# Attention of a fused attention and mixture-of-experts kernel: head loads reordered, and the work around each pair of heads placed by a table

## The chip, the cores and the metric

One core of a Trainium2 chip runs the whole program. The metric is device time in microseconds (us). Five engines work side by side, each through its own queue in order: TensorE (PE in the profile; PEld is its weight load), VectorE (DVE), ScalarE (ACT), GpSimd (POOL) and the sync engine (SP), which only issues DMAs. An engine that waits on a semaphore holds up everything behind it in its own queue.

## The reference

A block of 2 x 1024 tokens of width 256 attends to 154 context rows with 16 heads of width 16; then a gate sends each token to 2 of 8 experts.

```python
x = x + jnp.tanh(g_xattn[0]) * attention(layernorm(x), ctx, ctx, mask, Wq, bq, Wk, bk, Wv, bv, Wo, bo)
x = x + jnp.tanh(g_ffn[0]) * moe(layernorm(x), Wg, W1, b1, W2, b2)

def attention(q, k, v, mask, ...):            # 16 heads of 16
    qh, kh, vh = proj(q, Wq, bq), proj(k, Wk, bk), proj(v, Wv, bv)
    scores = einsum('bhqd,bhkd->bhqk', qh, kh) / sqrt(16)
    attn = softmax(where(mask == 0, -1e9, scores))
    return einsum('bhqk,bhkd->bhqd', attn, vh) -> [2, 1024, 256] @ Wo.T + bo

def moe(x, ...):                              # 8 experts, 2 per token, 538 slots each
    probs = softmax(xf @ Wg); topv, topi = top_k(probs, 2); gates = topv / topv.sum()
    # each token's row goes to the next free slot of its expert, in order of tokens
    h = gelu(expert_in @ W1 + b1); y = h @ W2 + b2
    out[token] += gate * y[slot]
```

## The kernel before

**Stages.** First a head: loads, the projection of the keys of both batches, the queries of the first chunk. Then attention over four chunks of 512 tokens (`NCH` = 4), each of eight pairs of heads (`PAIRS` = 8); below, pair n is pair n mod 8 of chunk n // 8, from 0 to 31. Then, from the last chunk's rows on, eight experts (from `turn_rows(0, 0)` to the end). The experts read rows that GpSimd has scattered to `expert_rows` in DRAM by indirect DMA, and SP loads them only when the scatters of all four chunks have landed.

**A pair of heads.** TensorE makes the scores (`scores`, six matmuls on three banks, L1072 and L1073: the mask, then keys against queries). ScalarE takes their exponentials (`exps`, three, L549). VectorE makes the low halves of them (`lows`, L686, 103 x 1536), so that TensorE can multiply with bfloat16 halves; `values` (24 small matmuls, L1088 and L1089) gives the output, which ScalarE copies out (`pv_out`). Exponentials and low halves lie in two buffers, used in turn.

**The shift.** A softmax needs each row's maximum ahead of the exponentials. For the chunk after the current one TensorE makes the scores a second time by rows (`score_rows`, L1033 and L1035, 32 tiles per chunk, two banks), and VectorE takes a maximum of each (`maxes`, L728). `m_halves` (VectorE), `shift_rows` (TensorE) and `m_rows` (ScalarE) turn the maxima into rows of the next chunk's queries; a DMA (`m_spread`) copies them to the other pairs. For chunk 0 this is done ahead of everything (`first_score_rows`, `first_maxes`, L719).

**Queries.** `norm_x` (VectorE, with a power on GpSimd between, L427), `transposes` (TensorE, L1011), `queries` (L1017), `q_high` (ScalarE) and `q_low` (VectorE, L711) make the next chunk's queries; SP writes them to DRAM and reads them back in another order (`q_bounce`). Row tiles wait for that.

**After a chunk.** A chain of steps over four engines: `attend` (VectorE), transposes (TensorE), output projection (L1017), `residual`, `norm_x2` (VectorE, with the power on GpSimd), transposes, gate logits (TensorE, L1017), `choose`, `place` (VectorE, some 16 tiny instructions each) and `dispatch` (GpSimd, 8 indirect DMAs, L453). `add_bias` (GpSimd, L435) prepares the residual.

**Order.** It is written out by hand, per engine. In pair j of a chunk: queries for the next chunk at j = 0 and 1, all 32 row tiles at j = 3 to 6 (eight a pair, two between each quarter of `values` of pair j - 1), the chain after the previous chunk at fixed j (`post`: attend 0, transposes 1, projection and residual 2, transposes 4, logits 5, choose 6, place 7). `values` of a pair run one pair behind its scores.

The small results of TensorE share two banks in turn, in the order of the list of `misc_turns`; a step begins only when the step two places ahead of it in that list has been read (`begin`, `released`).

## Time and profile before

| what | us |
|---|---|
| median of 3 runs (lowest, highest) | 542.91 (542.15, 543.58) |
| the profiled execution, by its own time | 544.45 |
| its span, first to last instruction | 542.6 |
| first row tile starts | 38.77 |
| first low halves start (pair 0) | 60.49 |
| last chunk's `attend` starts | 259.77 |
| experts start | 308.4 |

The profiled execution is 1.85 us longer than its span, and 1.5 us longer than the median. Over the span TensorE is busy 77%, VectorE 63%, ScalarE 29%, GpSimd 28%; the mean granted TensorE clock is 0.87 of full speed.

### The profile page before, as it was taken

The page shows a single profiled execution, that of the slowest core. Times are in us where ns is not written, and L with a number is a line of the kernel's source. Part 1 is how long each engine was busy: PE and PEld are TensorE (multiplying, and loading weights), DVE is VectorE, ACT ScalarE, POOL GpSimd, SP SyncE. Part 2 cuts the span into 40 slices and gives each one's busy share as a digit, 9 for nine tenths or more (in the row PEclk, how much of TensorE's full clock was granted, in tenths as well). Part 3 has the DMA queues.
Part 4 walks back from the last instruction along what each step waited for, and adds up shares of the span by engine and source line. Part 5 has one row for each costly group of instructions (what it writes and reads, how often), then busy time and mean ns, then how long its engine had stood idle before and what let it go on. Part 6 is the DMA issues. An engine that isn't in the chain of part 4 may idle for free.

```text
span 542.6 us, 8670 instructions
## 1 busy us (share of the span) xinstructions
PE 416.1 (77%) x3336; PEld 323.8 (60%) x3336; DVE 339.7 (63%) x810; ACT 156.1 (29%) x337; POOL 152.5 (28%) x124
## 2 busy tenths in 40 slices
PE   3318979797956796976640199999999999999890
PEld 1104645464634564665530179898989898979790
DVE  3538789877686787866446048485848484848420
ACT  1100523542334333544110151414141415050500
POOL 6240001301117200520504103334434343434342
PEclk9858889898877997788565589999999999999996
DMA  8990146225722500220211311818282718161221
GB/s 233 231 244 15 30 126 221 77 74 147 239 64 72 138 1 1 68 69 1 80 39 49 112 42 15 211 24 216 32 211 28 215 22 218 19 178 21 26 26 17
DMA packets 46227, 52.21 MB, mean 96 GB/s; under 512 B 11304, under 2 KB 42494, under 8 KB 45848
## 3 DMA queue, kind: packets, MB, share of 16 engines
q1 hardware_dynamic: 26288, 28.69, 18.7%
q0 software_dynamic: 14528, 16.77, 14.7%
q10 hardware_dynamic: 5376, 6.27, 3.8%
q8 instruction: 23, 0.38, 0.3%
q14 instruction: 12, 0.10, 0.1%
HBM read 37.57 MB, written 18.20 MB: 103 GB/s over the span
## 4 chain that ended last, share of the span: by engine, by line
PE 56%; DVE 14%; POOL 8%; DMA 8%; issue 7%; ACT 2%; SPq 1%; ACTq 1%; POOLq 1%; DVEq 0%
PE ps L1222 9%; PE ps L1223 8%; PE ps L1242 7%; PE ps L1244 7%; PE ps L1243 6%; POOL expert_rows L453 6%; PE ps L1033 4%; DVE pl L686 4%; PE ps L1017 4%; PE ps L1035 3%; DMA qs<-q_high 2%; DMA k_low<-khl 2%; PE ps L1072 2%; PE ps L1011 2%; PE ps L1073 2%
## 5 line engine op out<-in xcount | busy, mean ns | idle before, releaser
L1244 PE MATMUL ps<-w,p 128*108 128x256 bf16 (+1 forms) x320 | 88.1, 275 | 0.0
L646 ACT ACTIVATE x<-ps,b1c 128x270 f32<-128x270 f32 x112 | 48.3, 482 | 128.7 <-PE ps L1222 128.7
L1242 PE MATMUL ps<-w,x 128*108 128x256 bf16 (+1 forms) x280 | 77.3, 276 | 1.8 <-DVE p L686 1.7
L1243 PE MATMUL ps<-qs,x 128*108 128x256 bf16 (+1 forms) x280 | 75.7, 270 | 0.0
L686 DVE TENSOR_TENSOR p<-x 128x538 bf16<-128x538 f32 x56 | 40.3, 720 | 48.1 <-ACT x L646 48.1
L1222 PE MATMUL ps<-ks,w 128*128 128x270 bf16 x256 | 67.9, 284 | 1.9 <-DVE ks L686 1.9
L1223 PE MATMUL ps<-ks,w 128*128 128x268 bf16 x256 | 67.0, 284 | 0.0
L1033 PE MATMUL ps<-mq,idb 128*128 128x308 bf16 x128 | 42.7, 338 | 29.1 <-DMA qs<-q_high 27.9
L686 DVE TENSOR_TENSOR pl<-p 103x1536 bf16<-103x1536 f32 x32 | 56.8, 1777 | 10.7 <-ACT p L549 10.7
L500 POOL DMA_INDIRECT out_y<-ou,idt x20 | 40.4, 2018 | 80.9 <-DVE ou L972 62.1
L453 POOL DMA_INDIRECT expert_rows<-xs,dsti x32 | 33.9, 1060 | 95.4 <-DVE xs L830 87.0
L500 POOL DMA_INDIRECT out_y<-xs,idt x20 | 40.1, 2005 | 71.5 <-DVE xs L972 63.7
L549 ACT ACTIVATE p<-ps 103x512 f32<-103x512 f32 x96 | 51.9, 600 | 12.1 <-PE ps L1073 10.9
L728 DVE TENSOR_REDUCE nm<-ps 128x2 f32<-128x308 f32 x96 | 42.0, 474 | 15.1 <-PE ps L1035 10.8
L686 DVE TENSOR_TENSOR qs<-w 128x256 bf16<-128x256 f32 x128 | 45.1, 415 | 0.0
L1033 PEld LDWEIGHTS ps<-mq,idb 128*128 128x128 bf16 x128 | 13.5, 106 | 50.7 <-issue 20.2
L1072 PE MATMUL ps<-mt,idb 103*103 103x512 bf16 x96 | 42.7, 444 | 0.0
L1073 PE MATMUL ps<-qs,ks 128*103 128x512 bf16 x96 | 42.1, 438 | 0.0
L1035 PE MATMUL ps<-ks,qs 96*128 96x308 bf16 x128 | 41.6, 330 | 0.0
L1244 PEld LDWEIGHTS ps<-w,p 128*108 128x108 bf16 (+1 forms) x320 | 40.3, 126 | 0.0
L1088 PE MATMUL ps<-vs,p 103*128 103x66 bf16 x384 | 37.1, 206 | 3.4 <-ACT ou L558 1.7
L1242 PEld LDWEIGHTS ps<-w,x 128*108 128x108 bf16 (+1 forms) x280 | 35.8, 128 | 3.5 <-DVE p L686 3.0
(138 smaller groups left out, 769.3 us busy)
## 6 DMA issues: line engine op xcount, KB each, us to landing
w<-in_W SPq DMA_DIRECT2D x12, 1024.0 KB, 7.1
expert_rows<-in_empty POOLq DMA_DIRECT2D x8, 546.4 KB, 4.8
w<-in_W ACTq DMA_DIRECT2D x4, 1024.0 KB, 7.6
mti<-expert_rows SPq DMA_DIRECT2D x8, 438.8 KB
qs<-q_high SPq DMA_DIRECT2D x8, 256.0 KB, 5.0
out_y<-x SPq DMA_DIRECT2D x4, 512.0 KB, 4.2
x<-in_x SPq DMA_DIRECT2D x3, 512.0 KB, 8.5
mti<-in_maskT POOLq DMA_DIRECT2D x1, 1344.0 KB, 16.7
```

Source lines behind the costliest of these rows:

```text
L453: pool.indirect_dma_start(out=rows, out_offset=bass.IndirectOffsetOnAxis(ap=dsti[:, k, t:t + 1].bitcast(U32), axis=0), in_=xs[:, c % 2, i, ...
L500: pool.indirect_dma_start(out=a["out"], out_offset=bass.IndirectOffsetOnAxis(ap=idt[0:n, e % 2, t:t + 1].bitcast(U32), axis=0), in_=yb[e % ...
L686: return dve.tensor_tensor(eng_out, full_, hi(full_), ALU.subtract)
L1033: pe.matmul(o.rearrange("p (h k) -> p h k", h=2), idb[:], mq[:, qt:qt + 1, :].to_broadcast([P, 2, KEYS]), start=True, stop=False)
L1035: return pe.matmul(o, qs[0:96, c % 2, j, i * P:(i + 1) * P], ks[0:96, b, j, 0:2 * KEYS], start=False, stop=True)
L1072: pe.matmul(o, idb[0:ROWS, 0:ROWS], mt[:, t, q0:q0 + QC], start=True, stop=False)
L1073: pe.matmul(o, ks[:, b, j, t * ROWS:(t + 1) * ROWS], qs[:, c % 2, j, :], start=False, stop=True).then_inc(sc_full[t], 1)
L1222: ma = pe.matmul(ps[:, H_BANK[b0], 0:CA], l, r[:, 0:CA], start=(n == 0), stop=(n == 5))
L1223: mb = pe.matmul(ps[:, H_BANK[b1], 0:CB], l, r[:, CA:CAP], start=(n == 0), stop=(n == 5))
L1242: pe.matmul(o, hh, wh, start=(m == 0), stop=False)
L1243: pe.matmul(o, hh, wl, start=False, stop=False)
L1244: mm = pe.matmul(o, hlo, wh, start=False, stop=(m == HM - 1))
```

## The change

**Head.** `maskT` (1344 KB) isn't loaded any more: TensorE turns the mask by transposes (`mask_columns`), ScalarE copies it out. GpSimd's small loads come behind its first work; `b2B` (1024 KB) and the token chunks 1 to 3, `wo` and `shift_sel` are loaded after the reads of the first queries have been issued or have landed. The reads of the keys are split: three from SP, three from GpSimd. The values' projection for batch 0 (`own_values(0)`) moves ahead of the first row tiles; `norm_x(1)` moves behind them.

**Attention.** Every step has a pair number of its own, in tables; each engine loops over the pairs and looks up what is due. `values` run two pairs behind, with three buffers (the third lies in what the experts use later for their rows). The queries of chunk c + 2 are made in chunk c (transposes at pair 5, projection at pair 6), those of chunk 1 at pairs 0 and 1. Row tiles are 0, 3, 3, 5, 9, 4, 8, 0 over the eight pairs of chunks 1 and 2, and 0, 0, 0, 7, 8, 8, 9, 0 in chunk 0. The chain after a chunk starts two pairs later and reaches into the chunk after the next (`EARLY`), except after chunk 2, where it must end within chunk 3 (`QUICK`). The experts are as before.

```diff
+STEPS = ("attend", "at", "wo", "resid", "xs", "x2t", "lg", "choose", "pos", "gate", "place")
+EARLY = dict(zip(STEPS, (2, 3, 4, 5, 6, 6, 7, 8, 9, 9, 10)))
+QUICK = dict(zip(STEPS, (2, 2, 3, 4, 5, 5, 6, 6, 7, 7, 7)))
+ROW_TILES = {0: (0, 0, 0, 7, 8, 8, 9, 0), 1: (0, 3, 3, 5, 9, 4, 8, 0), 2: (0, 3, 3, 5, 9, 4, 8, 0)}
+def due(step, c, j):
+    n = c * PAIRS + j
+    return [k for k in range(NCH - 1) if (k + 1) * PAIRS + (QUICK if k == NCH - 2 else EARLY)[step] == n]
+def fetch(step, c, j):
+    at = {"xt": (0, 5), "q": (1, 6), "xstat": (None, 3), "xn": (None, 4)}[step]
+    out = [1] if c == 0 and j == at[0] else []
+    if j == at[1] and c + 2 < NCH:
+        out.append(c + 2)
+    return out
...
+        def read_keys(q, par):
+            q.wait_ge(s_kout, 32)
+            q.wait_ge(s_zero, 2)
+            for g in range(3):
...
+            m_spread(0)
+            write_queries(1)
+            read_queries(1)
             for c in range(NCH):
-                if c + 1 < NCH:
-                    q_bounce(c + 1)
                 if c >= 1:
                     x2_out(c - 1)
+                if c + 2 < NCH:
+                    write_queries(c + 2)
                 if c + 1 < NCH:
                     m_spread(c + 1)
+                if c + 2 < NCH:
+                    read_queries(c + 2)
...
-            pool.dma_start(mti[0:MROWS], a["maskT"]).then_inc(s_maskt, 16)
...
+            read_keys(pool, 1)
             late_constants(pool)
             rsqrt(1, ve, rstd, s_ve, s_rstd)
+            pool.wait_ge(s_qin, 48)
             pool.dma_start(b2B[:], bcast(a["b2"], P)).then_inc(s_b2, 16)
...
+                    maxes(c + 1, row_tiles(c, j))
+                    if j == PAIRS - 1 and c + 1 < NCH:
                         m_halves(c + 1)
+                    lows(c * PAIRS + j)
+                    for k in due("attend", c, j):
+                        attend(k)
+                    for k in due("choose", c, j):
+                        choose(k)
+                    for k in fetch("q", c, j):
+                        q_low(k)
+                    for k in fetch("xstat", c, j):
+                        x_spread(k)
...
                     scores(c, j)
+                    for k in fetch("xt", c, j):
+                        pe.wait_ge(s_xn, QT * (k + 1))
+                        transposes("xt", k, lambda i, h: xn[:, i, h * P:(h + 1) * P])
+                    for k in fetch("q", c, j):
+                        queries(k)
...
+                    for r, g in enumerate(tiles):
+                        if g == 0:
                             pe.wait_ge(s_qin, 48 * (c + 2))
+                        score_row(c + 1, g)
+                        ready = (r + 1) * QT // len(tiles)
+                        if n >= 2 and ready > done:
+                            values(n - 2, range(done, ready))
+                            done = ready
```

At the head of a pair, ahead of `maxes`, VectorE's new loop also has `x_normed`, `x2_normed`, `residual` with `x2_spread`, and `place`; behind a pair's row tiles TensorE's has, in this order, `turn_heads`, `project_out`, `turn_tokens`, `gate_logits` and `positions`.

**Where it moves instructions.** First TensorE between the first chunk's queries and the first row tile (`s_qin`: the queries have landed). Before:

```order
L1017 MATMUL ps<-xt,wq 128x512 [waits s_xt,s_wq]
L1017 MATMUL ps<-xt,wq 128x512
L1017 MATMUL ps<-xt,wq 128x512 [waits s_xt]
L1017 MATMUL ps<-xt,wq 128x512
L1033 MATMUL ps<-mq,idb 128x308 [waits s_kin,s_qin,s_setup]
```

After:

```order
L1074 MATMUL ps<-xt,wq 128x512 [waits s_kl]
L1074 MATMUL ps<-xt,wq 128x512
L1195 MATMUL ps<-wv,ctxT 103x256 [waits s_ql,s_wv]
...
L1195 MATMUL ps<-wv,ctxT 103x256 [waits s_vf]
L1195 MATMUL ps<-wv,ctxT 103x256
L1122 MATMUL ps<-idb,mq 103x128 [waits s_vf,s_mq,s_idb]
...
L1122 MATMUL ps<-idb,mq 103x128 [waits s_mt]
L1122 MATMUL ps<-idb,mq 103x128 x3
L1090 MATMUL ps<-mq,idb 128x308 [waits s_kin1,s_kin0,s_qin]
```

The values' projection (L1195) and the turned mask (L1122) now stand between the two.

Second, the end of chunk 1. VectorE after the change, from the last row maximum of pair 14 (L779) on; L730 is low halves, L762 `q_low`, L793 and L794 `m_halves`, L844 the start of `choose`:

```order
L779 TENSOR_REDUCE nm<-ps 128x2 [waits mx_full1]
L730 TENSOR_TENSOR xgbuf<-xgbuf 103x1536 [waits sc_free2,sc_free1,sc_free0]
L762 SCALAR_TENSOR_TENSOR qhl<-ps,small,qhl 128x512 [waits s_qh] x2
L793 CAST mp<-nm 128x4x16 [waits s_m0,mx_free1,mx_free0]
L794 TENSOR_TENSOR mp<-nm,mp 128x4x16 [waits s_dve]
L730 TENSOR_TENSOR pl<-p32 103x1536 [waits sc_free2,sc_free1,sc_free0] x2
L844 TENSOR_REDUCE l12<-lg 128x4 [waits s_lg]
```

TensorE after the change, behind the value products of that pair (`s_ql`: `q_low` is done):

```order
L1151 MATMUL ps<-vs,pl 128x66
L1068 MATMUL ps<-idf,xs 128x128 [waits s_ql,s_xs]
L1068 MATMUL ps<-idf,xs 128x128 x3
L1068 MATMUL ps<-idf,xs 128x128 [waits s_ql]
L1068 MATMUL ps<-idf,xs 128x128 x3
L1134 MATMUL ps<-mt,idb 103x512 [waits sc_free0]
```

The same transposes before the change:

```order
L1011 MATMUL ps<-idf,xs 128x128 [waits s_x2,s_xs]
L1011 MATMUL ps<-idf,xs 128x128 x3
L1011 MATMUL ps<-idf,xs 128x128 [waits s_x2]
L1011 MATMUL ps<-idf,xs 128x128 x3
```

`q_low` now stands behind the last row maxima of a chunk, and the transposes of the tokens, which waited for the residual, wait for it.

Third, VectorE in chunk 3 around `attend` of chunk 2. Before (`attend` is L756 to L761, low halves L686, residual L772):

```order
L830 COPY xs<-s 128x4 [waits s_dve]
L756 RECIPROCAL rd<-ou 128x64 [waits misc_full0,pv_free]
L759 TENSOR_TENSOR at<-ou 128x32x16 x2
L761 TENSOR_TENSOR at<-at,rd 128x1024 [waits s_dve]
L686 TENSOR_TENSOR pl<-p 103x1536 [waits sc_free2,sc_free1,sc_free0] x3
L772 SCALAR_TENSOR_TENSOR x<-ps,small,x 128x512 [waits s_x2out,s_xb,misc_full0]
```

After (`attend` L806 to L811, low halves L730, residual L822):

```order
L885 COPY xs<-s12 128x4 [waits s_dve]
L730 TENSOR_TENSOR xgbuf<-xgbuf 103x1536 [waits sc_free2,sc_free1,sc_free0]
L806 RECIPROCAL rd<-ou 128x64 [waits misc_full0,pv_free]
L809 TENSOR_TENSOR at<-ou 128x32x16 x2
L811 TENSOR_TENSOR at<-at,rd 128x1024 [waits s_dve]
L730 TENSOR_TENSOR pl<-p32 103x1536 [waits sc_free2,sc_free1,sc_free0]
L822 SCALAR_TENSOR_TENSOR x2<-ps,small,x 128x512 [waits s_x2out,s_xb,misc_full0]
```

`attend` of chunk 2 moved behind the low halves of pair 26, and one pair's low halves stand between it and the residual where three stood.

## Rows read from the trace of the kernel before

**Rows 1.** Busy windows: window, length, PE, PEld, DVE, ACT, POOL, clock, DMA, GB/s.
```profile
0.00:40.00 40.00, 10.45 (x29) 5.55 (x30) 16.11 (x37) 4.98 (x8) 17.88 (x27) 0.80 0.98 234
60.49:109.14 48.65, 40.26 (x342) 24.13 (x341) 41.40 (x85) 20.43 (x40) 7.11 (x9) 0.93 0.39 122
109.14:168.60 59.46, 46.49 (x372) 30.01 (x371) 45.81 (x109) 20.58 (x41) 10.62 (x13) 0.84 0.41 127
168.60:225.02 56.42, 46.80 (x368) 29.88 (x367) 42.44 (x96) 20.58 (x41) 11.04 (x12) 0.83 0.19 50
225.02:259.77 34.75, 26.42 (x283) 20.55 (x281) 23.82 (x56) 16.95 (x35) 8.45 (x8) 0.84 0.13 43
259.77:308.40 48.63, 13.45 (x50) 11.11 (x51) 18.66 (x68) 2.79 (x6) 16.98 (x17) 0.57 0.22 75
308.40:542.60 234.20, 213.66 (x1808) 191.51 (x1808) 134.17 (x328) 67.09 (x161) 80.47 (x40) 0.96 0.40 89
```

**Rows 2.** Chain of waits, 0 to 62 us: start, length, what.
```profile
14.99 10.77 DMA k_low<-khl
...
31.20 7.47 DMA qs<-q_high
...
44.09 8.58 DVE nm L719 x12
...
52.92 0.24 DVE mp L743
```

**Rows 3.** DMA issues of the first 60 us: KB each, us to landing.
```profile
mti<-in_maskT POOLq DMA_DIRECT2D x1, 1344.0 KB, 16.7
```

**Rows 4.** Timeline: start, length, engine, line, operation; in brackets idle before, releaser.
```profile
38.77 0.42 PE L1033 MATMUL ps<-mq,idb 128*128 128x308 bf16 x1 [18.99 <-DMA qs<-q_high]
...
66.40 0.37 SPq L353 DMA_DIRECT2D q_high<-qhl  x1
...
75.25 0.44 PE L1033 MATMUL ps<-mq,idb 128*128 128x308 bf16 x1 [3.67 <-DMA qs<-q_high]
...
87.54 3.89 DVE L728 TENSOR_REDUCE nm<-ps 128x2 f32<-128x308 f32 x8
91.35 1.75 DVE L686 TENSOR_TENSOR pl<-p 103x1536 bf16<-103x1536 f32 x1
```

**Rows 5.** VectorE's windows around single steps: window, length, busy (count), clock, DMA, GB/s.
```profile
53.90:60.49 6.59, 5.11 (x21) 0.74 0.21 39
67.96:73.40 5.44, 5.12 (x23) 1.00 0.74 179
152.23:155.93 3.70, 3.15 (x20) 1.00 0.00 0
157.92:160.63 2.71, 2.33 (x16) 0.50 0.47 85
160.54:162.57 2.03, 1.96 (x10) 0.50 0.00 0
165.75:168.65 2.90, 2.87 (x6) 0.50 0.26 92
```

**Rows 6.** Chain of waits over the span: start, length, what (TensorE's steps).
```profile
59.25 0.87 PE ps L1011 x8
61.43 3.45 PE ps L1017 x8
...
106.63 0.43 PE ps L1072
...
116.90 3.47 PE ps L1017 x16
```

**Rows 7.** Timeline again: gate logits, a wait behind them, and steps beside `add_bias`.
```profile
25.12 4.11 DVE L699 TENSOR_SCALAR xn<-x,mv,rstd 128x256 f32<-128x256 f32 x4 [1.20 <-POOL rstd L427]
...
109.14 2.27 DVE L686 TENSOR_TENSOR pl<-p 103x1536 bf16<-103x1536 f32 x1
...
141.53 2.04 PE L1017 MATMUL ps<-wgf,att 128*128 128x8 f32 x16
...
146.75 3.90 DVE L728 TENSOR_REDUCE nm<-ps 128x2 f32<-128x308 f32 x8 [3.06 <-PE ps L1035]
```

543 lines of the change are left out of this document (283 added, 260 removed).

## The prediction

> **What bounds the kernel now.** I read the span by windows first [rows 1], cut at the low halves of pairs 0, 8, 16, 24 and at the last `attend`. The experts take 234.2 us of the 542.6 and the change doesn't touch them. The 48.6 us between the last `attend` and the experts are one chain of short steps with TensorE at a mean clock of 0.57; its order is kept, and I cost the change at nothing there: GpSimd now has six of chunk 2's eight scatters ahead of the tail's power, but `place(2)` comes a pair earlier, so they are done before the power is wanted, 14 us into the tail.
>
> In the four attention windows (48.65 + 59.46 + 56.42 + 34.75 = 199.3 us) VectorE is busy 41.4 + 45.8 + 42.4 + 23.8 = 153.5 us, more than any other engine can claim as a bound: TensorE's 160 us include stretches at half clock (means 0.83 to 0.93). So VectorE is the bound wherever it isn't left waiting, and it waits or stands in small gaps for 46 us. In the steady place the reader sees it: eight row maxima in 3.89 us, then low halves, with nothing between [rows 4]. The row maxima and low halves of a pair take 0.487 x 8 + 1.67 = 5.5 us there.
>
> Ahead of that stands the head: TensorE idles 19 us until the first row tile at 38.77 [rows 4]. Its chain is the write of the keys (10.8 us) and the read of the queries (7.5 us) [rows 2] on DMA engines that are 98% busy [rows 1]. That is contention: the same round trip of the queries in chunk 0, written at 66.40, lets the row tiles start at 75.25, 8.9 us for both legs [rows 4].
>
> **The head.** Removed from in front of the first tile: the mask's transpose, 1344 KB [rows 3], and, moved behind the reads, `b2B`, three token chunks, `wo` and `shift_sel`: about 4 MB of the 9.4 MB that 40 us at 234 GB/s move [rows 1]. What is left, some 5 MB, would take 21 us at that rate, so the chain sets the time. The keys are ready about 1 us later than the 14.6 us of before, since the tokens' transposes go first (0.87 us) [rows 6]; say 16. Their write: 3 to 4 us instead of 10.8, to 20. Three issues instead of six at 0.61 us (the last ends at 22). The queries are ready at 20 and written by 23.5; the read takes the rest of the 8.9 us, 6, plus up to 1 for the transfers behind it: first tile at 30.3. Bounds: 28.8, where `own_values(0)` ends (`q_low` at 20, the mask in 1.8, then 6.6 us [rows 5]), and 36 if the DMA stays as crowded as it was. I take 30.3: gain **8.5**.
>
> From the first tile to the end of `m_halves` it takes 53.16 - 38.77 = 14.4 us [rows 2], unchanged (VectorE's 16 maxima). Then, before, `own_values(0)` and its wait kept the low halves of pair 0 back to 60.49, 7.3 us. Now `norm_x(1)` stands there: statistics 2.0 [rows 5], 1.2 for GpSimd's power, 1.3 for the scaling, and 0.6 of small ones, 5.1. Gain **2.2**.
>
> **Attention.** No VectorE work goes away: per window of the changed kernel it is, with 1.67 for low halves, 0.487 a maximum, 0.75 x 2 `q_low`, 2.0 + 1.3 a norm, 3.7 `choose`, 2.7 `place`, 2.9 `attend` [rows 5] and 1.5 a residual: chunk 0 41.3, chunk 1 42.1, chunk 2 44.0, chunk 3 34.6; sum 162. (These are slots with their small gaps; the windows of before hold 163 by the same prices, so their real waits come to 36.) The question is only how much VectorE waits. Between the last maximum of one pair and the first of the next it waits for whatever TensorE has there beyond VectorE's own work there, less some 0.4 us that TensorE is ahead. Check on a row of before: the gate logits (2.04) and six score matmuls at half clock (0.43 each, 2.6) against low halves: 0.2 + 2.0 + 2.6 - 0.4 - 1.7 = 2.7 us (0.2 is the last quarter of the value products); seen 3.06 [rows 6, 7].
>
> By this, with six score matmuls at 1.3 (2.6 at half clock), pair by pair:
> - chunk 0: until the first maxima 3.9 (three low halves, `q_low`, `own_values(1)` 5.4 fill 12 of the 15.9 us that the queries' round trip leaves, as before), 1.2 for the first tiles at half clock, 1.2 for the power (statistics and scaling of chunk 2 now follow each other directly), 1.8 for the mask's transposes and the tokens' at pairs 4 and 5, 2.9 for the queries at pair 6 (0.2 + 1.3 + 3.45 - 0.4 - 1.7), 1.75 for the shift rows at its end: 12.7. Beside GpSimd's `add_bias`, which moves from the DMA wait to beside the low halves, three of these take 2.27 instead of 1.75 [rows 7]: +1.0 net of waits. 55.0.
> - chunk 1: its first row tiles are at pair 9, and the queries of chunk 2 are written behind the `q_low` of pair 6 and read behind `m_spread`, so they land some 8.4 us after `m_halves` of pair 7; low halves of pair 8 start 3.4 us after it and take 1.7: wait 3.7 with the latency of the first tile, less what starts beside it, half clock 0.9. Power 1.2. Projection at pair 12 (3.47) [rows 6] against 1.67 + 3.5: 0.6. Queries at pair 14: 1.6. End of chunk: the transposes of the tokens wait for `q_low`, then scores, logits, shift rows, `m_rows`, scores, exponentials: 10.8 us against 5.3 of VectorE's: 5.5. Sum 13.5. 55.6.
> - chunk 2: `choose(0)` fills the wait for the queries. 0.9 at pairs 20 and 21, 4.8 at the end (no `q_low` to wait for, but none to fill the time either). 49.7.
> - chunk 3: VectorE has `choose` and `place` of chunk 1 in addition (6.4), and chunk 2's whole chain within six pairs. From `attend(2)` to its residual only one pair's low halves cover transposes, a copy, scores and half the projection (0.9 + 1.3 + 0.7 + 1.75 at full clock, 7.6 at half) where three covered it: 4.5. From the scaled tokens to `choose(2)` two pairs' low halves cover a chain of 6.3 to 9.3: 4.5. The residual's second half 1, the last pairs' value products and copies 2. Sum 12. 46.5.
>
> Together 206.8 us against 199.3: **+7.5**. So the spreading pays in chunks 1 and 2 (-3.9, -6.7) and loses it in chunks 0 and 3 (+6.3, +11.7), where the work that left the others arrives. Both ends: with every wait at its full-clock value 32 us of waits in all (-4.5 against before), with half clock in most 58 (+21).
>
> Result: 542.6 - 8.5 - 2.2 + 7.5 = 539.4 of span, 541.3 for the profiled run; against the median of 542.9, **539.7**.
>
> **A rule weighed.** A norm's scaling that takes 1.38 us alone took 4.11 beside `add_bias`, low halves 2.27 instead of 1.75 [rows 7]. The Trainium skill, "SBUF — State Buffer", section "SBUF: two separate sides", says that VectorE and GpSimd share a port pair as an exclusive lock, and that a DMA issued from GpSimd can be held back while VectorE holds it. The trace agrees on the first. By the second the three key reads from GpSimd would stand behind VectorE's mask conversion; rival 2 prices that from rows.
>
> **Rivals.** 1. *The spreading works as drawn*: TensorE stays at full clock and the gaps found above stay at their lower ends: 12 us less, 527.7. For it: TensorE's work at full clock is some 36 us a chunk against VectorE's 42 to 44. Against: the waits are for latencies (DMA, the chain), not for load. 2. *The head gains little*: GpSimd issues its key reads late or they land late, behind its six small loads and beside VectorE's work; the first tile comes at 35: 539.7 + 4.7 = 544.4, no change. 3. *Slower*: TensorE, blocked in chunk 3 by `positions(1)` behind `choose(1)` and by the transposes behind `attend(2)`, falls to half clock and stays there. Its 24 us of chunk 3 become 47, and the window 53 instead of 46.5; with 1 us more at the end of chunks 1 and 2, 548. It decides from a mean clock in that window under about 0.65. For it: 0.57 in the tail [rows 1]. Against: the same window had 0.84 with 10.9 us of idle VectorE.
>
> **Chances.** Forecast (537 to 542.5) 0.47; rival 1 (525 to 534) 0.20; between them 0.05; rival 2 0.13; rival 3 0.15. A measurement can tell 0.3%, 1.6 us. Faster: 0.20 + 0.05 + 0.38 of the forecast = 0.63; same: 0.08 + 0.11 of rival 2 = 0.19; slower 0.18. The range holds all but the outer half of rivals 1 and 3: 528 to 547.
>
> **What would show it.** First row tile at 29 to 32; low halves of pair 0 near 49.8; low halves of pairs 8, 16 and 24 some 55, 56 and 50 us apart; the last `attend` 46 us after pair 24, near 256; transposes of tokens in pair 14 released by `q_low`; VectorE waiting longest in chunk 3 between `attend` and the residual. It is wrong if the chunks' windows come under 48 us (rival 1), if the first tile starts after 33 (rival 2), or if the clock of the last window is under 0.65 (rival 3).

## The result, and the profile after

The changed kernel takes 557.93 us (median of 4, 554.99 to 559.77) against 542.87 for the kernel before (4, 542.15 to 543.58): a ratio of 1.027 (1.023 to 1.031). It is slower by 2.7%, where 539.7 us and a range of 528 to 547 had been predicted. The profiled run took 559.12 us with a span of 557.3 (before: 544.45 and 542.6).

Busy windows of the changed kernel, cut at the same places as [rows 1]: the low halves of pairs 0, 8, 16 and 24, the last `attend`, and the start of the experts. Columns: window, length, PE, PEld, DVE, ACT, POOL, granted clock, DMA share, GB/s.

```profile
0.00:50.28 50.28, 29.32 (x124) 15.77 (x125) 28.73 (x75) 9.15 (x15) 12.14 (x23) 0.88 0.60 154
50.28:109.70 59.42, 46.92 (x334) 28.93 (x333) 39.62 (x81) 22.32 (x42) 15.17 (x18) 0.84 0.41 135
109.70:171.37 61.67, 48.45 (x377) 32.63 (x375) 40.19 (x76) 21.74 (x42) 8.24 (x10) 0.83 0.35 107
171.37:223.22 51.85, 41.22 (x369) 28.52 (x366) 40.55 (x94) 18.99 (x40) 11.05 (x10) 0.87 0.16 46
223.22:274.00 50.78, 34.83 (x310) 26.70 (x310) 32.42 (x91) 18.50 (x38) 17.12 (x12) 0.70 0.10 36
274.00:322.66 48.66, 13.68 (x51) 11.29 (x51) 18.85 (x67) 2.79 (x6) 16.06 (x16) 0.57 0.21 72
322.66:557.30 234.64, 213.96 (x1808) 191.73 (x1808) 135.30 (x328) 66.95 (x161) 81.56 (x40) 0.96 0.38 89
```

The head ends 10.2 us earlier (50.28 against 60.49). The tail and the experts are as before (48.66 and 234.64 against 48.63 and 234.2). The four attention windows take 223.7 us where they took 199.3: 24.4 us more, and 24.4 - 10.2 leaves 14.2 of the 14.7 us by which the span grew. One thing makes single windows hard to compare: before the change `attend` stood just ahead of the low halves at which a window begins, now it stands behind them, so that its 2.9 us of VectorE's work count one window later. VectorE's work in them is the same (39.62 + 40.19 + 40.55 + 32.42 = 152.8 us against 153.5). Its idle time grew from 45.8 to 70.9 us, and the last window, with 18 us of it, has a mean clock of 0.70.

What VectorE waited for in the four windows together, in us in total, number of waits and the longest one; first after:

```profile
DVE pl L730 <- ACT p L587: 23.7, 6, 5.3
DVE nm L779 <- PE ps L1091: 22.9, 25, 3.1
DVE xgbuf L730 <- ACT xgbuf L587: 4.4, 3, 2.8
DVE x L822 <- PE ps L1074: 3.5, 4, 1.0
...
DVE l L844 <- ACT lg L575: 2.4, 1, 2.4
DVE qhl L762 <- ACT qhl L546: 1.5, 2, 1.0
DVE xs L744 <- POOL rstd L448: 1.0, 1, 1.0
```

and before:

```profile
DVE nm L728 <- PE ps L1035: 10.8, 13, 3.1
DVE pl L686 <- ACT p L549: 10.7, 5, 3.4
DVE qhl L711 <- ACT qhl L513: 7.4, 6, 2.6
DVE xs L699 <- POOL rstd L427: 4.9, 3, 2.7
DVE xn L699 <- POOL rstd L427: 3.0, 2, 1.9
DVE x L772 <- PE ps L1017: 0.6, 3, 0.2
```

Two kinds of wait were to be paid down by the change, and were: for the queries' high halves (7.4 to 1.5) and for the norm of the residual (4.9 to 1.0). Two grew by more: low halves that wait for exponentials (the third buffer is `xgbuf`; 28.1 against 10.7) and row maxima that wait for TensorE (22.9 against 10.8). Two small ones grew as well: the residual's for the projection (0.6 to 3.5) and `choose`'s for the logits (none to 2.4).

Of the first kind, 15.1 us of 28.1 lie at the ends of three chunks, between the row maxima's halves (`m_halves`) and the first low halves of the next chunk: 2.79 us at the end of chunk 0, 8.40 of chunk 1, 3.89 of chunk 2. The kernel before has no such wait there. At the end of chunk 1 (timeline: start, length, engine, line, operation, idle before and releaser):

```profile
165.04 1.76 DVE L730 TENSOR_TENSOR pl<-p 103x1536 bf16<-103x1536 f32 x1 [3.83 <-ACT p L587]
171.37 1.76 DVE L730 TENSOR_TENSOR pl<-p 103x1536 bf16<-103x1536 f32 x1 [4.57 <-ACT p L587]
```

Another 9.0 us lie in chunk 3, and 4.0 at the start of chunk 0.

The new order also makes ScalarE stand. At the start of chunk 1:

```profile
119.54 0.60 ACT L587 ACTIVATE p<-ps 103x512 f32<-103x512 f32 x1 [0.26 <-PE ps L1135]
126.25 0.39 ACT L596 ACTIVATE ou<-ps 128x264 f32<-128x264 f32 x1 [6.11 <-DVE at L811]
126.53 1.56 ACT L587 ACTIVATE xgbuf<-ps 103x512 f32<-103x512 f32 x3
...
126.78 0.19 PE L1150 MATMUL ps<-vs,p 103*128 103x66 bf16 x1 [3.45 <-ACT ou L596]
```

`pv_out` copies the value sums of the new chunk's pair 0 into `ou`, which `attend` of the old chunk must have read first. `attend` now stands behind the low halves of the new chunk's pair 2, so ScalarE stands for 6.11 us with the next pair's exponentials behind it, and TensorE's value products of pair 9 wait for that copy. The same wait is 6.86 us in chunk 2 and 6.23 in chunk 3. VectorE's low halves don't wait behind it in chunks 1 and 2. Its row maxima do for 1.3 us in chunk 1 (0.61, 0.36 and 0.37) and for 1.6 in chunk 2 (0.90, 0.36 and 0.37).

One source of the second kind is seen in chunk 0, where the norm of chunk 2's tokens now stands ahead of a pair's row maxima (timeline of the changed kernel, VectorE and, last, TensorE's first row tile behind the stop):

```profile
75.11 1.40 DVE L735 BATCH_NORM_STATS2 st<-x 128x6 f32<-128x256 f32 x4
...
78.35 1.38 DVE L744 TENSOR_SCALAR xn<-x,mv,rstd 128x256 f32<-128x256 f32 x4 [1.23 <-POOL rstd L448]
79.64 0.86 DVE L779 TENSOR_REDUCE nm<-ps 128x2 f32<-128x308 f32 x2
80.90 0.99 DVE L779 TENSOR_REDUCE nm<-ps 128x2 f32<-128x308 f32 x2 [0.40 <-PE ps L1091]
82.26 0.99 DVE L779 TENSOR_REDUCE nm<-ps 128x2 f32<-128x308 f32 x2 [0.36 <-PE ps L1091]
...
80.17 0.44 PE L1090 MATMUL ps<-mq,idb 128*128 128x308 bf16 x1 [4.94 <-DVE nm L779]
```

TensorE has filled both banks of row products and stands for 4.94 us while VectorE norms. Its granted clock is 0.50 behind that (1.2 GHz, window 79.64 to 84.53), a pair of row tiles then takes 1.36 us, and VectorE waits 0.40, 0.36 and 0.36 us between pairs of maxima, of which eight took 3.89 us in a row before [rows 4]. The Trainium skill, "TensorE: Matmul & The Clock Gate", section "HAM oscillation — how this bites in real kernels", describes this for waits on a DMA, with the part behind every wait starting cold; the trace agrees, with a wait on VectorE in the DMA's place.

### The profile page after: what moved, and what is told of

Same layout as the page of the kernel before. It is cut to its first block, busy times and chain, and to the rows that moved or that the text cites. A ratio compares the mean times of both kernels' runs of the same rounds, so it can differ in the third digit from the quotient of the medians.

```text
span 557.3 us, 8729 instructions
## 1 busy us (share of the span) xinstructions
PE 428.4 (77%) x3360; PEld 335.6 (60%) x3360; DVE 335.7 (60%) x810; ACT 160.4 (29%) x343; POOL 161.4 (29%) x127
## 4 chain that ended last, share of the span: by engine, by line
PE 60%; DVE 18%; DMA 7%; issue 5%; POOL 4%; ACT 3%; SPq 1%; POOLq 1%; ACTq 1%; DVEq 0%
PE ps L1311 9%; PE ps L1312 8%; PE ps L1331 7%; PE ps L1074 6%; PE ps L1333 6%; PE ps L1332 6%; PE ps L1090 3%; DMA qs<-q_high 3%; POOL expert_rows L474 3%; PE ps L1068 3%; PE ps L1091 3%; DVE pl L730 2%; PE ps L1134 2%; PE ps L1135 2%; DVE nm L779 2%
## 5 line engine op out<-in xcount | busy, mean ns | idle before, releaser
L730 DVE TENSOR_TENSOR p<-x 128x538 bf16<-128x538 f32 x56 | 40.3, 720 | 48.2 <-ACT x L690 48.2
L474 POOL DMA_INDIRECT expert_rows<-xs,dsti x32 | 37.7, 1179 | 86.4 <-DVE xs L885 78.0
L779 DVE TENSOR_REDUCE nm<-ps 128x2 f32<-128x308 f32 x96 | 43.6, 475 | 25.9 <-PE ps L1091 22.9
L730 DVE TENSOR_TENSOR pl<-p 103x1536 bf16<-103x1536 f32 x22 | 38.5, 1750 | 23.7 <-ACT p L587 23.7
L1134 PE MATMUL ps<-mt,idb 103*103 103x512 bf16 x96 | 44.9, 468 | 3.6 <-ACT qs L562 2.8
L730 DVE TENSOR_TENSOR qs<-w 128x256 bf16<-128x256 f32 x128 | 45.2, 414 | 0.0
L448 POOL TENSOR_TENSOR rstd<-ve,half 128x4 f32<-128x4 f32 x8 | 9.8, 1225 | 121.7 <-DVE ve L740 121.7
L1135 PE MATMUL ps<-qs,ks 128*103 128x512 bf16 x96 | 44.8, 467 | 0.0
L587 ACT ACTIVATE p<-ps 103x512 f32<-103x512 f32 x66 | 36.5, 597 | 26.1 <-PE ps L1135 25.8
L1091 PE MATMUL ps<-ks,qs 96*128 96x308 bf16 x128 | 43.3, 344 | 0.0
L1090 PEld LDWEIGHTS ps<-mq,idb 128*128 128x128 bf16 x128 | 13.5, 106 | 43.5 <-DVE nm L779 23.0
```

What stands on the lines that cost most here:

```text
L730: return dve.tensor_tensor(eng_out, full_, hi(full_), ALU.subtract)
L779: dve.tensor_reduce(nm[:, i, 2 * j:2 * j + 2], ps[:, MX[n % 2], 0:2 * KEYS].rearrange("p (h k) -> p h k", h=2), AX.X, ALU.max, negate=True ...
L1090: pe.matmul(o, idb[:], mq[:, qt, 0:2 * KEYS], start=True, stop=False)
L1091: return pe.matmul(o, qs[0:96, c % 2, j, i * P:(i + 1) * P], ks[0:96, b, j, 0:2 * KEYS], start=False, stop=True)
L1134: pe.matmul(o, idb[0:ROWS, 0:ROWS], mt[:, t, q0:q0 + QC], start=True, stop=False)
L1135: pe.matmul(o, ks[:, b, j, t * ROWS:(t + 1) * ROWS], qs[:, c % 2, j, :], start=False, stop=True).then_inc(sc_full[t], 1)
```

## The experiments

The theory after the result: the head's gain is real; the rest is lost to three things, the block of `pv_out` by `attend`, half clock behind stretches in which only VectorE works, and chunk 2's chain squeezed into chunk 3. The rivals: the new head pushes its work into the loop, or the queries fetched a chunk ahead and the second pair of distance cost by themselves. Each kernel was timed beside the kernel before, and a ratio is to that; differences in us are of medians, to the changed kernel's 557.93 where nothing else is said. Windows come from one profiled run of each kernel. How far such a window can be trusted is seen where kernels don't differ: up to chunk 1 the changed kernel and those with `attend` earlier, with the row tiles late and with the chains earlier are the same program, and chunk 0 took 59.4, 59.7, 60.0 and 57.0 us in them; pair 0's low halves started between 50.1 and 52.8 us in the changed kernel and the seven variants of it from `attend` earlier to queries as before, whose heads are the same.

### The new head alone

The attention loop of the kernel before with the changed kernel's order of loads, turned mask, split key reads, and `norm_x(1)` behind the first maxima.

```diff
-            norm_x(1)
...
+            own_values(0)
             first_maxes()
             m_halves(0)
+            norm_x(1)
```

> The attention loop of the kernel before, with the head of the changed one (order of loads, the mask turned on TensorE, key reads on two queues, queries written by ScalarE). Theory: the whole loss sits in the reordered attention, and the head alone gains the 10.2 us by which pair 0's low halves came earlier (50.28 against 60.49): 532.7 us, its four chunk windows at the 199.3 us of before. Rival: work that the new head pushes into the loop (the second half of the mask's transposes, loads that come late, GpSimd's loads) is what lengthens the chunks; then the windows grow here too, by 5 us or more, and the time is 538 or above. A third, in which the head's gain is lost because the experts or the tail start no earlier, gives 542.

538.98 us, ratio 0.992 (0.990 to 0.994); the profiled run took 538.41. Its windows:

```profile
50.28:103.23 52.95, 43.70 (x363) 27.20 (x362) 41.51 (x83) 22.89 (x45) 14.16 (x17) 0.89 0.39 129
103.23:162.73 59.50, 46.89 (x371) 30.21 (x370) 45.94 (x109) 20.41 (x41) 10.61 (x13) 0.82 0.41 127
162.73:219.26 56.53, 46.76 (x368) 29.75 (x367) 42.68 (x96) 20.58 (x41) 11.05 (x12) 0.83 0.18 49
219.26:252.29 33.03, 25.04 (x283) 19.84 (x281) 23.82 (x56) 16.79 (x35) 8.45 (x8) 0.86 0.13 46
```

So the whole loss does sit in the reordered attention, and the head alone beats both kernels. But it is worth 4.7 us by the medians (6.0 by the profiled runs), not 10.2: chunk 0 takes 52.95 us, not 48.65, and gives 4.3 back. Chunks 1 and 2 stand, chunk 3 is 1.7 us shorter. The theory had its place right and took the head for 6 us too much; the time is the rival's (538 or above), though the windows together grew by 2.7 us, not 5. What holds chunk 0 is looked at further down.

### One part of the new attention order undone at a time

Attend a pair earlier:

```diff
-EARLY = dict(zip(STEPS, (2, 3, 4, 5, 6, 6, 7, 8, 9, 9, 10)))
-QUICK = dict(zip(STEPS, (2, 2, 3, 4, 5, 5, 6, 6, 7, 7, 7)))
+EARLY = dict(zip(STEPS, (1, 3, 4, 5, 6, 6, 7, 8, 9, 9, 10)))
+QUICK = dict(zip(STEPS, (1, 2, 3, 4, 5, 5, 6, 6, 7, 7, 7)))
```

> The changed kernel with attend one pair earlier (one pair into the next chunk, not two), so that ScalarE's copy of the value sums of the next chunk's pair 0 needn't wait for it. Theory that this block is a main part of the loss (three blocks of 6.1, 6.9 and 6.2 us on ScalarE, behind which exponentials and value products queue): the blocks shrink below 2 us, and of their 19 us some 6 to 10 come off: 548 to 552 us. Rival, that the blocks are covered by VectorE's other work and the half clock of TensorE is what costs: 556 to 559, and VectorE waits as long as before, now at attend itself for the last value sums.

548.92 us, 9.0 less than the changed kernel (ratios 1.011, 1.007 to 1.014, against 1.027). Of ScalarE's waits for `attend`, 19.2 us in three, one of 1.55 is left. Chunks 1 and 3 shrink by 3.9 and 8.5 us, chunk 2, which had the longest block, not at all (52.00 against 51.85). So the place of `attend` costs 9.0 us, the most of the parts undone alone. That ScalarE's block is what costs is not shown, for the edit does more: in chunk 1, 1.8 of the 3.9 us are waits for row tiles ahead of the place where `attend` stood, which it now covers; and in chunk 3 the transposes behind `attend` start a pair earlier too. There the trace of the changed kernel decides against the block:

```profile
237.55 1.97 PE L1068 MATMUL ps<-idf,at 128*128 128x128 f32 x8 [5.51 <-DVE at L811]
...
237.59 0.39 ACT L596 ACTIVATE ou<-ps 128x264 f32<-128x264 f32 x1 [6.23 <-DVE at L811]
...
240.41 0.60 ACT L587 ACTIVATE p<-ps 103x512 f32<-103x512 f32 x1 [0.26 <-PE ps L1135]
...
242.84 1.76 DVE L730 TENSOR_TENSOR pl<-p 103x1536 bf16<-103x1536 f32 x1 [5.35 <-ACT p L587]
```

ScalarE's copy was done by 238, and the exponentials of pair 27 still had to wait for scores, which stood on TensorE behind the transposes that waited 5.51 us for `attend`.

Useless matmuls where TensorE stood:

```diff
+                    if n in FILL:
+                        pe.wait_ge(pv_free, n - 2)
+                        for _ in range(FILL[n]):
+                            pe.matmul(ps[:, PVB, 272:512], idb[:], mq[:, 0, 0:240], start=True, stop=True)
                     for r, g in enumerate(tiles):
```

> The changed kernel with useless matmuls (identity by mask columns, 128x240, into unused columns of the value bank) ahead of the row tiles or scores of eleven pairs in which TensorE stood idle (pairs 3, 4, 9, 10, 12, 17 to 19, 26, 28, 29; 8 to 40 of them); nothing that is used changes. Theory that the half clock after these idle stretches costs: the mean granted clock of the four chunk windows rises from 0.84, 0.83, 0.87, 0.70 to 0.9 or more, and 4 to 8 us come off: 550 to 554. Rival, that the waits are for latencies and order (the attend block, the chain of chunk 2), whatever the clock: the clock rises and the time stays at 557 to 560.

552.25 us, 5.7 less (ratio 1.018, 1.011 to 1.024). Windows of VectorE's norm and of the eight maxima behind it, in the changed kernel:

```profile
75.11:79.64 4.53, 0.12 (x5) 0.00 (x0) 3.24 (x14) 0.14 (x1) 1.66 (x2) 0.97 0.25 76
79.64:84.53 4.89, 4.36 (x33) 2.88 (x34) 3.65 (x10) 0.07 (x1) 3.24 (x5) 0.50 0.48 158
```

and with the useless matmuls:

```profile
74.99:79.53 4.54, 3.39 (x35) 2.96 (x33) 3.25 (x14) 0.90 (x2) 1.66 (x2) 1.00 0.20 57
79.53:83.94 4.41, 3.87 (x33) 2.43 (x34) 3.55 (x9) 0.06 (x1) 3.26 (x5) 0.70 0.51 166
```

TensorE's busy 0.12 us became 3.39, the clock behind rose from 0.50 to 0.70, and the maxima took 0.48 us less. Over the chunks the clock rose to 0.89, 0.92, 0.95 and 0.89, and most of the gain lies in chunk 3: 43.83 us where it was 50.78. Work that computes nothing made the kernel faster, so half clock costs here; but chunks 0 and 1 gave only 1.6 and 1.0 us and chunk 2 grew by 1.0, so it is not the main cause there.

Row tiles in pairs 3 to 6 only:

```diff
-... 1: (0, 3, 3, 5, 9, 4, 8, 0), 2: (0, 3, 3, 5, 9, 4, 8, 0)}
+... 1: (0, 0, 0, 7, 8, 8, 9, 0), 2: (0, 0, 0, 7, 8, 8, 9, 0)}
```

> The changed kernel with the row tiles of chunks 1 and 2 dealt to pairs 3 to 6 as 7, 8, 8, 9, in place of 3, 3, 5, 9, 4, 8 over pairs 1 to 6; chunk 0 has this deal already. Theory, that the thin deals (three tiles with a third of the value products each) leave TensorE in small pieces at half clock and put VectorE's waits at 0.36 us a tile: the windows of chunks 1 and 2 lose 2 to 4 us together, 553 to 556. Rival, by which the thin deals cover chain waits at pairs 1 and 2 (what the change was drawn for): these pairs then have low halves alone, VectorE waits there for the scores and exponentials, and the time rises by 3 to 8 us, to 561 to 566.

552.00 us, 5.9 less (ratio 1.018, 1.012 to 1.024). Chunk 1 falls by 5.0 us and chunk 2 by 0.5; the rival, that the thin deals cover waits, is out. Chunk 3, which the edit doesn't touch, falls by 5.2 (45.61), with a clock of 0.87 instead of 0.70. It was expected to stay, and the time at 553 or above. The two profiled runs differ by 9.15 us, the medians by 5.9, so some 3 us of these falls are one run against another; which of them is not known. With four runs each, the intervals of this ratio and of the one before just touch that of the changed kernel.

The three together:

> The changed kernel with all three edits together: attend one pair earlier, the row tiles of chunks 1 and 2 dealt as 7, 8, 8, 9 over pairs 3 to 6, and the useless matmuls ahead of pairs 3, 4, 12, 18, 19, 26, 28 and 29. Alone they gave 9.0, 5.9 and 5.7 us. Theory that they are separate causes: the gains add, about 537 us, below the kernel before. Rival, that they all mend the same thing (TensorE stands, falls to half clock and lengthens whatever follows, and chunk 3's window, which shrank from 50.8 to 42.3, 45.6 and 43.8 us in the three runs though two of the edits hardly touch it): then it stops at 543 to 547, with chunk 3 at 41 to 43 and chunk 0 still at 58 to 60.

542.43 us, ratio 0.999 (0.997 to 1.001): 15.5 less where the parts sum to 20.6 (the useless matmuls stand at eight of the eleven places). The rival holds on the sum, nearly: they overlap in chunk 3, which was shortened by each and stays at 42.8 with all. Chunk 0 took 55.2 us at a clock of 0.97, under the 58 to 60 expected, but it is the same program as in the run with useless matmuls alone, which took 57.85 at 0.89: one run against another.

Value products one pair behind:

```diff
-                    if n >= 2:
-                        pv_out(n - 2)
+                    if n >= 1:
+                        pv_out(n - 1)
```

(the same in TensorE's loop; `attend` in pair 0 of the next chunk)

> The changed kernel with the value products one pair behind the scores, as before the change, not two; attend then stands in pair 0 of the next chunk, since ScalarE's copy for that chunk's pair 0 comes a pair earlier. Theory: two pairs behind gains nothing by itself, since the low halves are ready long before either way, and only brings the attend block; so this is at least as good as attend one pair earlier, 545 to 549 us. Rival, that the distance keeps TensorE from waiting for low halves: then value products wait for VectorE in each pair, the clock falls below 0.87, and the time stays above 553.

543.70 us (10 runs, 537.28 to 548.04), ratio 0.998 (0.995 to 1.002): 14.2 less than the changed kernel, and 5.2 less than with `attend` alone moved; 545 to 549 had been expected. TensorE does wait for low halves more (7.0 us in five waits, 3.4 in one before the edit), as the rival had it, but the time fell. The profiled run behind its windows took 546.11, so their sum may be some 2 us too long for the median. The second pair of distance gains nothing, and with the place of `attend` that it requires it accounts for 14.2 of the 19.0 us between the changed kernel and the new head on the old loop. What the distance costs without `attend` is not separated.

The chains of chunks 0 and 1 a pair earlier as well:

```diff
-EARLY = dict(zip(STEPS, (1, 3, 4, 5, 6, 6, 7, 8, 9, 9, 10)))
+EARLY = dict(zip(STEPS, (1, 2, 3, 4, 5, 5, 6, 7, 8, 8, 9)))
```

> The changed kernel with attend one pair earlier (548.9 us as measured), and with the chains of chunks 0 and 1 also a pair earlier: projection 2 and 3 pairs into the next chunk, logits at 6, choose at 7, place at 9, so that less of chunk 1's chain lies in chunk 3's first pairs beside that of chunk 2. Theory that chunk 3 (42.3 us against 34.75 before) is long because two chains meet there: choose(1), 3.7 us, leaves it, chunk 3 falls to 38 to 40 and the time to 545 to 547. Rival, that chunk 3 is long because chunk 2's own chain has less cover there: it stays at 41 to 43, chunk 2 grows by 3 to 4, and the time stays at 548 to 551.

547.23 us, ratio 1.007 (1.004 to 1.010), against 1.011 (1.007 to 1.014): not told apart by the times. In the profiled run (542.59, the lowest of ten) chunk 3 is at 40.13 us with VectorE busy 29.32, not 32.30, so `choose(1)` did leave it, for chunk 2, and `choose(0)` went from there to chunk 1, which grew (60.08 against 57.72).

Queries made in pairs 0 and 1 of the chunk before, on the kernel with the row tiles late:

```diff
-    at = {"xt": (0, 5), "q": (1, 6), "xstat": (None, 3), "xn": (None, 4)}[step]
...
+    if step in ("xt", "q"):
+        return [c + 1] if j == ("xt", "q").index(step) and c + 1 < NCH else []
+    return [c + 2] if j == {"xstat": 3, "xn": 4}[step] and c + 2 < NCH else []
```

> The changed kernel with rows late (7, 8, 8, 9 over pairs 3 to 6; 552.0 us as measured) and the next chunk's tokens turned and queries made in pairs 0 and 1 of the chunk before it, as in the kernel before, not a chunk ahead in pairs 5 and 6. Theory that fetching ahead is what lengthens chunk 0 (60.0 us, against 53.0 with the new head alone) and gives nothing back with this deal of row tiles: chunk 0 falls to 55 to 57, chunks 1 and 2 rise by 1 to 2 each, 549 to 552 us. Rival, that fetching ahead pays in chunks 1 and 2 (56.7 and 51.4 against 59.5 and 56.4): these rise by 4 to 6 together or more than chunk 0 gives, and the time is 555 or above.

547.17 us, ratio 1.007 (1.004 to 1.010), 4.8 less than the kernel it starts from. Chunk 0 falls from 59.97 to 52.44, chunks 1 and 2 rise from 56.69 and 51.38 to 58.89 and 54.85, chunk 3 stays at 45.56. Both sides were off: less time than the 549 to 552 expected, chunk 0 under 55, chunks 1 and 2 up by what the rival had. By the windows fetching a chunk ahead costs 7.5 us in the first chunk and gives 5.7 back, 1.9 net; the other 3 of the 4.8 us are not placed.

All of these set back, leaving the deal 7, 8, 8, 9, the third buffer, the token norms in mid chunk, `attend` behind the low halves of pair 0 and the places of the value products' quarters among the row tiles:

> The changed kernel with every part of its new order but one set back: value products one pair behind, queries made in pairs 0 and 1, row tiles in pairs 3 to 6 alone, the chain after a chunk where it was. What is left of the change is the head, a third buffer of exponentials, the deal 7, 8, 8, 9, the place of the token norms and value products in thirds. If the parts measured one by one account for the whole loss, this comes to the time of the old order with the new head, 538 to 541 us, with chunk 3 near 33 to 36. Rival, that something common to all variants so far (chunk 3 was never under 40 us in any of them) is in what is left: then chunk 3 stays at 38 or more and the time at 544 or above.

541.41 us, ratio 0.995 (0.992 to 0.998); chunk 3 at 37.73. The parts account for all but 2.4 us of what lies between the changed kernel and the new head on the old loop. Chunk 3 lies between what the two sides expected. The 3.0 us over the 34.75 of the kernel before are `attend` itself, which has changed windows and not grown: VectorE is busy for 26.93 us in this one against 23.82. `attend` of chunk 2 starts here at 221.20, behind the window's start at 219.52; in the kernel before it starts at 222.13, ahead of its 225.02.

This run is also the only one that takes most of the waits at the ends of chunks away. They come to 15.1 us in the changed kernel, to between 14.1 and 16.0 in the five runs from `attend` earlier to one pair behind, to 10.6 both with the chains earlier and with the queries as before, and to 3.4 here. So no part undone alone accounts for them.

The windows of the profiled runs side by side (us; each from a windows view like those above; "profiled run" is the time of that one run):

| kernel | chunk 0 | chunk 1 | chunk 2 | chunk 3 | sum | profiled run | median |
|---|---|---|---|---|---|---|---|
| before | 48.7 | 59.5 | 56.4 | 34.8 | 199.3 | 544.5 | 542.9 |
| changed | 59.4 | 61.7 | 51.9 | 50.8 | 223.7 | 559.1 | 557.9 |
| new head, old loop | 53.0 | 59.5 | 56.5 | 33.0 | 202.0 | 538.4 | 539.0 |
| attend earlier | 59.7 | 57.7 | 52.0 | 42.3 | 211.7 | 548.3 | 548.9 |
| useless matmuls | 57.9 | 60.6 | 52.9 | 43.8 | 215.2 | 552.4 | 552.3 |
| row tiles late | 60.0 | 56.7 | 51.4 | 45.6 | 213.7 | 550.0 | 552.0 |
| these three | 55.2 | 56.8 | 49.8 | 42.8 | 204.6 | 540.8 | 542.4 |
| one pair behind | 58.9 | 56.1 | 49.8 | 43.5 | 208.3 | 546.1 | 543.7 |
| chains earlier | 57.0 | 60.1 | 49.1 | 40.1 | 206.3 | 542.6 | 547.2 |
| queries as before | 52.4 | 58.9 | 54.9 | 45.6 | 211.7 | 546.9 | 547.2 |
| all set back | 52.3 | 60.2 | 55.0 | 37.7 | 205.3 | 542.0 | 541.4 |

### Where the head's gain went, and a faster kernel

Chunk 1's queries made in the head, on the new head with the old loop:

```diff
             own_values(0)
+            norm_x(1)
             first_maxes()
             m_halves(0)
-            norm_x(1)
+            q_low(1)
```

(TensorE turns and multiplies chunk 1's tokens between the first row tiles; their load moves up behind the mask)

> The kernel before with the new head (539.0 us as measured), and the queries of chunk 1 made in the head: its tokens are loaded behind the mask, normalized while VectorE waits for the first row tile (5.55 us idle there), turned and multiplied by TensorE between the first row tiles, and written at about 47 us, not 58.4. The question is where 4.3 us of the head's 10.2 went in chunk 0 (53.0 us against 48.65). Theory: the round trip of chunk 1's queries, which the old head had hidden, now ends last there (written at 58.37, first maximum at 68.53): with it earlier the first maximum of chunk 1 follows own_values(1), near 63, chunk 0 falls to 47 to 49 and the time to 533 to 535. Rival, that chunk 0 is held by other work of the new head (the mask's second half, GpSimd's bias additions): then it stays above 51 and the time at 537 to 539.

537.92 us, ratio 0.988 (0.984 to 0.993), not told apart from the 0.992 it starts from: the rival's time, by another way. Chunk 0 fell to 48.45 as the theory had it, but its start moved by nearly as much (timeline of this kernel, VectorE's `q_low`, TensorE's shift rows, VectorE's low halves of pair 0):

```profile
48.37 1.41 DVE L729 SCALAR_TENSOR_TENSOR qhl<-ps,small,qhl 128x512 bf16<-128x512 f32 x2
...
49.26 0.58 PE L1084 MATMUL ps<-idb,mp 128*128 128x128 bf16 x4 [2.65 <-DVE qhl L729]
...
54.16 1.77 DVE L704 TENSOR_TENSOR pl<-p 103x1536 bf16<-103x1536 f32 x1 [3.84 <-ACT p L564]
```

The work is not hidden: 3.9 us come back ahead of the first low halves. And chunk 1's first maximum, at 68.15, is hardly earlier than 68.53: VectorE takes it right behind `own_values(1)` and a pair of low halves, without a wait. That work, not the queries' round trip, now sets the start. Chunk 1 is 2.9 us shorter (56.65), and against that the experts of this one profile are 4.9 us longer than in the kernel it starts from, though nothing in them was changed; what the edit is worth to within 3 us is therefore not settled.

The same with useless matmuls at six places where TensorE stands:

```diff
+                        if (c in (1, 2) and j == 3) or (c == 1 and j == 7):
+                            pe.wait_ge(pv_free, c * PAIRS + j - 1)
+                            for _ in range({11: 24, 19: 16, 15: 36}[c * PAIRS + j]):
+                                pe.matmul(ps[:, PVB, 272:512], idb[:], mq[:, 0, 0:240], start=True, stop=True)
```

> The same as the kernel with chunk 1's queries in the head, and useless matmuls where TensorE stands: ahead of the first row tiles (24), of the row tiles of pairs 11 and 19 (24 and 16), of the shift rows of pair 15 (36), of the turned tokens of pair 16 (20) and of chunk 2's in pair 28 (20). Theory, that half clock behind idle stretches costs in the old order as well: the mean clocks of chunks 1, 2 and 3 rise from 0.82, 0.83 and 0.86 to above 0.9 and 3 to 5 us come off. Rival, that in the old order VectorE's own work covers it: the clock rises, the time stays within 1.5 us.

532.35 us (4 runs, 529.75 to 534.23), ratio 0.978 (0.973 to 0.984): 5.6 us less by the medians, at mean clocks of 0.93, 0.92 and 0.91 in chunks 1 to 3. The windows show only part of it: chunk 1 is 0.5 longer, chunk 2 2.7 and chunk 3 0.7 shorter, and of the 7.6 us between the two spans 5.1 lie in the experts, 235.75 against 230.64 us from their first gathered rows on, though neither kernel touches them. It is the first of the two that is odd: in the other profiles of this document this stretch took 230.2 to 231.9 us. The runs tell that this kernel is faster; that all of the 5.6 us is the clock's doing is not shown.

The pieces of chunk 1's queries dealt finer:

```diff
-                    if u == 8 or u == 11:
-                        queries(1, (u // 3 - 2,))
+                    if u == 6 or u == 9:
+                        queries(1, (u // 3 - 2,))
```

> The old order with the new head, chunk 1's queries made in the head and useless matmuls (532.4 us as measured), with the pieces of chunk 1's queries dealt finer between the first row tiles: the tokens turned behind the third pair of tiles, each half of the queries three pairs later, and its low halves taken between two maxima, not behind the last. In the run without useless matmuls the 16 first maxima took 14.7 us from first to last, not 12.2, TensorE's shift rows waited 2.65 us for the low halves of the queries, and pair 0's low halves came at 54.16, 3.9 us later than with the new head alone. Theory that this is the order's doing: pair 0's low halves come at 51 to 52.5, and the time is 529 to 531. Rival, that it is the work itself (TensorE's 5 us of turning and queries lie between maxima wherever they stand): they stay at 54 or later, and the time at 532 to 533.

532.39 us (6 runs), ratio 0.979 (0.975 to 0.983), the same as the one before. The theory failed: the low halves of pair 0 came at 56.94, later still, since the first maxima now waited 1.68, 1.10 and 1.10 us for TensorE and then gave way twice to `q_low` (0.74 each). The work costs what it costs wherever it stands between the maxima.

## Why the prediction was wrong

**The head, to pair 0: right.** The first row tile came at 31.10 (predicted 30.3), `mp` ended at 45.06, low halves of pair 0 at 50.28 (49.8). Two slips in the sum did no harm: 8.9 less 3.5 us is 5.4 for the read, not 6, and `own_values(0)` would have ended at 28.4, not 28.8.

The rule weighed there did bite, for one key read of three, and at no cost. VectorE converts the mask from 20.48 on, and GpSimd's second issue ends with it (two views of the same stretch):

```profile
20.48 1.56 DVE L920 TENSOR_SCALAR mq<-xgbuf 128x2464 bf16<-128x2464 int32 x2
...
20.06 0.61 POOL L352 DMA_DIRECT2D ks<-k_high  x1 [8.50 <-DMA k_low<-khl]
...
20.65 1.41 POOL L352 DMA_DIRECT2D ks<-k_high  x1
22.05 0.58 POOL L352 DMA_DIRECT2D ks<-k_low  x1
```

The first and the third issue took 0.61 and 0.58 us, the one beside the conversion 1.41, up to 22.06, where the conversion had ended at 22.04. It is so in all thirteen profiles with the key reads split like this: the issue that meets the conversion takes 1.15 to 1.87 us and ends within 0.03 us of its end. The second half of that rule of the Trainium skill ("SBUF — State Buffer", "SBUF: two separate sides") says that GpSimd can't write a DMA's descriptors while VectorE holds the shared ports; the trace agrees for the one issue that met the conversion. It cost nothing because the first row tile waited for the read of the queries, 4.39 us behind the turned mask, and SP issues that.

**The head, to the end: too high.** The prediction took 10.7 us at pair 0 as a gain of the kernel, and for the stretch behind it said that the round trip of chunk 1's queries leaves 15.9 us "as before". With the new head that round trip begins later against pair 0, since `norm_x(1)` stands right ahead of it and TensorE turns the tokens at half clock (1.97 us). From low halves of pair 0 to the first maximum of chunk 1 the old loop with the new head took 18.3 us, the changed kernel 19.0, the kernel before 15.5. What the head is worth alone is 0.8%, 4.7 us by the medians.

**Attention: this step failed.** The forecast was +7.5 us, from 36 us of waits before to 44; it became +24.4, by the same count 62 us of waits. VectorE's work was priced about right; the term that was mis-sized is what it waits. The "both ends" reached +21, and even that was too short (its lower end should read -5.3, not -4.5: 162 + 32 against 199.3). The range ended at 547, below the 548 of its own third rival. By its parts:

- Chunk 0: 55.0 predicted, 59.4 seen. The largest miss is at its start, until the first maxima: 3.9 priced, 6.9 seen (3.20 for exponentials, 1.5 for `q_low`, 0.8 for exponentials, 1.3 for the first tile). The transposes of the mask and of the tokens at pairs 4 and 5 were priced at 1.8 (seen 2.48), the queries' projection at pair 6 at 2.9 (3.06), the shift rows at the end at 1.75 (2.79). The norm was priced at 1.2 for the power alone (1.23); that TensorE stands through all of it and that eight row tiles then run at half clock, 1.1 us of VectorE's waits, was left out. With the queries as before, the chunk is 7.5 us shorter.
- Chunk 1: 55.6 predicted, 61.7 seen. The end of the chunk was priced at 5.5 and took 8.40. Row tiles at half clock were priced at 0.9; VectorE waits 0.7 us for them in pair 9, 3.1 in pairs 10 and 11 around `attend`, and 1.1 behind the norm. ScalarE's block isn't in the sum at all. The rows needed for it were there to be read: `attend` must come before the copy of the next chunk's pair 0, which the two-pair distance puts behind pair 2's exponentials, the very pair in which `attend` now stands. The prediction asked what `attend` waits for and not who waits for `attend`. Thin row tiles have no term in the sum; undone, they gave 5.0.
- Chunk 2: 49.7 predicted, 51.9 seen. This is the only window in which the new order pays (4.6 us). Its end was priced at 4.8 (seen 3.89); the waits for row tiles, priced at 0.9, were 4.3.
- Chunk 3: 46.5 predicted, 50.8 seen. The places were right, the sizes were not. From `attend` to the residual 4.5 us were priced and 5.35 + 0.61 seen; from the scaled tokens to `choose(2)` 4.5 priced and 3.66 + 2.43 seen. Both are the half-clock end of the prediction's own figures, 7.6 less 1.7 and 9.3 less 3.4, where it took a value in between. The 1.01 for the norm's power was not in the sum.

In short, what failed is the price of VectorE's waits, 44 us where 62 came: where TensorE first stands and then works at half clock the prediction took values below those of half clock, or none. Why the wait at the end of chunk 1 was 8.4 and not 5.5 us no run separates.

**The details foretold.** The transposes of tokens in pair 14 were released by `q_low` (a wait of 2.81 us); VectorE's longest wait of chunk 3 lay between `attend` and the residual; tail and experts didn't move.

**The rivals.** The third, half clock in chunk 3, had the right sign and place, and the best of the times (548). Its decision point did not hold: the clock was 0.70, not under 0.65, and of the two causes that it names it was the second, the transposes behind `attend(2)` (TensorE stands 5.51 us for it, and 2.53 for `positions(1)`), with TensorE at 0.50 for the 8.3 us from `attend` on:

```profile
234.56:242.84 8.28, 5.29 (x32) 3.93 (x33) 2.90 (x5) 3.38 (x6) 4.13 (x4) 0.50 0.18 64
```

With 0.87 in the whole window the same instructions took 45.6 us (row tiles late), with 0.70 50.8; that is rival 3's mechanism at a smaller price. Neither ScalarE's block nor the second pair of distance, which with the place of `attend` was the costliest part by the runs, was in any rival.

## What to carry to other kernels

When a step moves, list what it releases as well as what it waits for: the buffer that it reads is somebody's to overwrite, and the engine that stands for it holds everything queued behind. But price such a stand by what the busiest engine waits for: ScalarE stood for 6.23 us in chunk 3, and VectorE's wait there was set by TensorE. Running an engine further behind needs every consumer of its buffer to keep the new distance; here the extra pair of distance gained nothing and brought the late `attend`. And a gain at one milestone is not a gain of the kernel: undo all but that part, and see which windows behind it give it back. Before comparing windows, check that the same steps lie between the two cuts.

## What the runs showed of the hardware

- A TensorE stretch of 4.5 us with 0.12 us of work was followed by one at a granted clock of 0.50 (1.2 GHz); with 3.39 us of useless matmuls in it, by one at 0.70. Useless matmuls took 5.7 us off one kernel and, at six places, went with 5.6 off another.
- One window with the same instructions took 50.8 us at a mean clock of 0.70 and 45.6 at 0.87 (45.6 and 0.87 again in a third kernel), where only earlier windows had been edited. Another took 57.9 us at 0.89 and 55.2 at 0.97 with nothing edited ahead of it. One profiled window is not good to better than some 3 us here.
- An issue of a DMA by GpSimd that met VectorE's conversion of 128x2464 int32 to bf16 took 1.41 us, where its neighbours took 0.61 and 0.58, and ended 0.02 us behind the conversion. SP's three issues took 2.0 us in all beside it.
